# Layer 1's top-k scores one step ahead, and the 64-token attention's masked keys at the head of a body

## The diff under test

There are two parts. First, TensorE and ScalarE do the scores and the copy of top-k step i+1 in step i (steps 0 and 1 both in step 0); VectorE and GpSimd read them in the same step as before. The PSUM plan follows. The wait of a copy keeps its form: copy j waits for the picking and centring of the three-buffers-old item, which for j = i+1 is one step younger than it was. Second, layer 1's A stream has one more step, at position -0.01, ahead of all others of the body. On TensorE, VectorE and ScalarE this step is empty; on GpSimd it is the one that makes `kwin`, since the code there stands before the first yield.

```diff
 def a_uses(l, b):
     if l == 1:
+        yield []
         yield from ([("P", ("wm", 2 * t + p)) for p in range(2)] for t in range(TT))
...
+def scores_at(i):
+
+    return [j for j in ((0, 1) if i == 0 else (i + 1,)) if j < G * TT]
...
     if l == 1:
         for i in range(G * TT + TAIL + 1):
-            fills = [("S", ("ts", i))] if i < G * TT else []
+            fills = [("S", ("ts", j)) for j in scores_at(i)]
...
     if which == "A":
-        return spread(n, 0.05, 0.86)
+        return [-0.01] + spread(n - 1, 0.05, 0.86) if lb[0] == 1 else spread(n, 0.05, 0.86)
...
             def window_attention(l, b):          # TensorE
                 vs = values_of(l, b)
+                yield
                 pe.wait_ge(*is_read("Y", l, b, "v"))
                 pe.wait_ge(kwin_ready.sem, kwin_ready.value(l, b, 1))
...
                 def topk_attention():            # TensorE
                     for i in range(G * TT + TAIL + 1):
-                        if i < G * TT:
-                            g, t = divmod(i, TT)
-                            key = ("R", l, b, "ts", i)
+                        for j in scores_at(i):
+                            g, t = divmod(j, TT)
+                            key = ("R", l, b, "ts", j)
...
             def window_attention(l, b):          # ScalarE
-                for _ in range(TT):
+                for _ in range(1 + TT):
                     yield
...
                     for i in range(G * TT + TAIL + 1):   # ScalarE
-                        if i < G * TT:
-                            if i >= 3:
-                                act.wait_ge(picked.sem, picked.value(l, b, i - 2))
-                                act.wait_ge(centred.sem, centred.value(l, b, i - 2))
-                            copy(srow[:, (i % 3) * HG * LC:(i % 3 + 1) * HG * LC], ("R", l, b, "ts", i),
+                        for j in scores_at(i):
+                            if j >= 3:
+                                act.wait_ge(picked.sem, picked.value(l, b, j - 2))
+                                act.wait_ge(centred.sem, centred.value(l, b, j - 2))
+                            copy(srow[:, (j % 3) * HG * LC:(j % 3 + 1) * HG * LC], ("R", l, b, "ts", j),
                                  slice(0, HG * LC))
...
             def attention(l, b):                 # VectorE
                 if l == 1:
+                    yield
                     for t in range(TT):
```

## The program it belongs to

```python
def _self_attn(h, w_qkv, b_qkv, w_so, b_so):            # layer 1
    qkv = jnp.roll(h @ w_qkv + b_qkv, -SHIFT, axis=1)
    qkv = qkv.reshape(B, nw, WIN, 3, H, D)               # windows of 64
    q, k, v = (qkv[:, :, :, 0], qkv[:, :, :, 1], qkv[:, :, :, 2])
    scores = jnp.einsum('bnqhd,bnkhd->bnhqk', q, k) / jnp.sqrt(jnp.float32(D))
    attn = jax.nn.softmax(scores, axis=-1)
    ...
def _topk_cross_attn(h, ctx, w_q, b_q, w_kv, b_kv, w_co, b_co):
    ...
    scores = jnp.einsum('bqhd,bkhd->bhqk', q, k) / jnp.sqrt(jnp.float32(D))
    top_s, top_i = jax.lax.top_k(scores, TOPK)           # 16 of 77
    attn = jax.nn.softmax(top_s, axis=-1)
    ...
```

## Baseline

| what | before |
|---|---|
| median of 3 runs | 2001.59 us (1999.44 to 2007.0) |
| profiled execution | 2001.97 us, span 1999.8 us, granted clock 0.837 |
| PE (TensorE) busy, whole span | 1580.8 us (79%) |
| DVE (VectorE) busy | 1209.2 us (60%) |
| ACT (ScalarE) busy | 803.4 us (40%) |
| POOL (GpSimd) busy | 301.1 us (15%) |
| 560 to 1140 us, about the four bodies in which R is at layer 1: PE, DVE, ACT, POOL busy | 415.44, 421.11, 195.43, 116.20 us of 580 |

### Profiler output for the unedited kernel

How to read it: one execution, slowest core, us unless ns; L and a number is a source line. 1 busy time by engine, 2 the same in 40 slices (tenths; PEclk the granted TensorE clock), 3 DMA queues, 4 the chain that set the end, 5 groups by cost and what they waited for, 6 DMA issues and landing times.

```text
span 1999.8 us, 26883 instructions
## 1 busy us (share of the span) xinstructions
PE 1580.8 (79%) x9716; PEld 676.6 (34%) x9750; DVE 1209.2 (60%) x4073; ACT 803.4 (40%) x994; POOL 301.1 (15%) x373
## 2 busy tenths in 40 slices
PE   2887889786766666667877888888889898988876
PEld 1222233324344443333432333333233333324243
DVE  3977766415156577686878775757667565653041
ACT  0044446561314234033264364545444354555512
POOL 1001110102021312210211211121212012102020
PEclk8578989897978688677787798999989898999977
DMA  5101010000000000100100201010100102000000
GB/s 200 32 18 50 17 34 1 3 1 1 9 1 26 1 1 17 32 1 1 50 0 1 79 1 50 1 50 1 50 1 12 38 1 50 1 8 6 1 6 6
DMA packets 23370, 42.99 MB, mean 21 GB/s; under 512 B 5883, under 2 KB 16187, under 8 KB 22856
## 3 DMA queue, kind: packets, MB, share of 16 engines
q1 hardware_dynamic: 22664, 36.17, 6.6%
q10 hardware_dynamic: 576, 5.11, 0.6%
HBM read 30.18 MB, written 11.08 MB: 21 GB/s over the span
## 4 chain that ended last, share of the span: by engine, by line
PE 56%; DVE 23%; ACT 9%; issue 8%; POOL 1%; DMA 1%; SPq 1%; ACTq 0%; DVEq 0%; POOLq 0%
PE ps L796 7%; DVE mx L1501 6%; PE ps L814 4%; PE ps L778 4%; PE ps L692 4%; PE ps L869 3%; PE ps L961 3%; PE ps L882 3%; PE ps L950 3%; ACT ptc L1092 3%; PE ps L783 3%; PE ps L873 3%; PE ps L846 2%; PE ps L629 2%; DVE ps L1498 2%
## 5 line engine op out<-in xcount | busy, mean ns | idle before, releaser
L1034 ACT ACTIVATE pt<-ps 128x1024 f32<-128x1024 f32 x384 | 388.8, 1022 | 468.1 <-PE ps L778 277.3
L1501 DVE TENSOR_REDUCE mx<-ps 128x1 f32<-128x512 f32 x512 | 323.0, 684 | 88.3 <-PE ps L692 87.3
L692 PE MATMUL ps<-kstack,qstack 48*128 48x512 bf16 x768 | 223.9, 444 | 67.0 <-DVE mx L1501 29.0
L796 PE MATMUL ps<-pt,vs 128*16 128x512 f32 x1536 | 218.8, 644 | 0.4 <-ACT pt L1034 0.4
L1498 DVE CUSTOM_DVE_ANT_0 ps<-ps,smask 128x512 f32<-128x512 f32 x256 | 171.4, 715 | 69.8 <-PE ps L692 69.6
L778 PE MATMUL ps<-qstack,kstack 51*128 51x512 bf16 x768 | 170.1, 417 | 28.7 <-ACT gact L1113 7.4
L692 PEld LDWEIGHTS ps<-kstack,qstack 48*128 48x128 bf16 x768 | 50.1, 95 | 285.6 <-issue 130.9
L1567 DVE RECIPROCAL mrden<-ps 128x16 f32<-128x16 f32 x64 | 16.3, 255 | 192.2 <-PE ps L814 191.7
L1523 DVE TENSOR_REDUCE cmx<-ps 128x8 f32<-128x616 f32 x96 | 76.2, 797 | 71.5 <-PE ps L846 36.0
L1092 ACT ACTIVATE ptc<-ps,kbias 77x1024 f32<-77x1024 f32 x64 | 67.8, 1105 | 84.2 <-PE ps L882 74.4
L869 PE MATMUL ps<-qT,kwide 32*77 32x512 f32 x384 | 85.6, 661 | 12.1 <-ACT ptc L1092 11.3
(11 more groups left out here) (221 smaller groups left out, 2567.3 us busy)
## 6 DMA issues: line engine op xcount, KB each, us to landing
qk_parts<-split SPq DMA_DIRECT2D x72, 128.0 KB, 2.4
qstack<-qk_parts SPq DMA_DIRECT2D x48, 96.0 KB
kstack<-qk_parts SPq DMA_DIRECT2D x48, 96.0 KB
qstack<-qk_parts SPq DMA_DIRECT2D x48, 64.0 KB
kstack<-qk_parts SPq DMA_DIRECT2D x48, 64.0 KB
w<-in_w ACTq DMA_DIRECT2D x1, 1856.0 KB, 11.7
w<-in_w ACTq DMA_DIRECT2D x1, 1728.0 KB, 17.3
qstack<-qk_parts SPq DMA_DIRECT2D x48, 32.0 KB
```

Source lines behind the costliest of these rows:

```text
L692: pe.matmul(take(*key)[:, :], qstack[r:r + STACK_Q, j * N + t * P:j * N + (t + 1) * P], kstack[r:r + STACK_Q, j * N:(j + 1) * N], start=Tr ...
L796: mm = pe.matmul(ob[o_r:o_r + VS, :], vs[:, (kt * H + hh) * VS:(kt * H + hh + 1) * VS], pt[:, o_p:o_p + N], start=kt == 0, stop=kt == TT - 1)
L1034: act.activation(pt[:, o_p:o_p + 2 * N], bank_of(*key)[:, :], ACT.Exp, scale=SCALE)\
L1501: dve.tensor_reduce(m1, bank[:, :], AX_X, ALU.max).then_inc(*emptied(*key))
```

## On the chip

Change in run time: -3.1%.

The changed kernel takes 1939.35 us (median of 4 runs, 1937.48 to 1943.71) against 2001.11 us beside it. The ratio is 0.9689, with a 95% interval of 0.9672 to 0.9706, so the change gives 62.2 us (58.8 to 65.6).

What follows compares the result with a forecast made beforehand. It took latency in program order, with no engine full, to bound layer 1's bodies. From 2001.6 us it subtracted 20 for the keys and 22 for the lead: about 1960 us, range 1935 to 1988 us.

Steps and rivals of the forecast that it cites:

- The keys: Layer 1 body starts: masked keys made ahead of other GpSimd work end TensorE's stalls at first window scores; 20 us gained.
- the next wait: Behind the first window scores: the wait for the Y stream's normalised rows takes back some of 26 us, leaving 20 gained.
- The lead: Top-k steps: scores and copies one step ahead let VectorE start from a ready copy, bringing selections earlier; some 22 us gained.
- I count under half of the 56.9 us: Top-k: of VectorE's 56.9 us waits for copies, some 22 us gained, as TensorE's window-attention work and later waits stay.
- hold each other in turn: Top-k: VectorE waits 56.9 us for scores' copies, TensorE 46.6 us for VectorE's selection; the two queues alternate in holding.
- The strongest way to the other side: ScalarE's copies wait for second replacements: all 53 us back, keys saving 20, lead nothing, about 2035 us; chance of slower 0.06.

## Afterwards

### Why the prediction was right, and which term was too small

The main cause of the 62 us: in layer 1's top-k steps VectorE no longer stands for ScalarE's copies of the scores. These waits fell from 56.9 to 12.0 us, and with that part of the change alone the kernel took 1959.39 us, 47.1 us less than before (41.3 to 52.9). The rest are the masked keys, made ahead of GpSimd's other work in a body: with them alone it took 1981.75 us, 22.9 us less (19.0 to 26.5).

- **The keys, predicted 20 us, as TensorE's four stalls go and the next wait takes some back: right, at 22.9 us.** TensorE had stood 6.1, 8.0, 7.9 and 4.0 us at a body's first window scores, 26 us in all, for GpSimd's product of the keys, which came behind other work of the body. Made first, the product ended 7 us ahead of its reader. With only the product put back in its old place the four stalls came back, 25.6 us. The next wait took a little, as predicted: in the body of sequence 0 TensorE's wait for the normalised rows behind it grew from 1.0 to 3.2 us.
- **The lead, scores and copies one step ahead, predicted 22 us: the direction was right, the term was mis-sized; it measured 47.1 us alone, and 39 us on top of the keys (62.2 less 22.9).** The step that failed is "I count under half of the 56.9 us", argued from TensorE's work in the window attention that stays. In three of the four bodies the lead alone shortened the body by as much as VectorE's waits fell: 17.6 by 17.6, 10.8 by 10.2, 7.0 by 7.1 us; in the third it was 4.4 by 9.3 us. VectorE, idle for 16 to 38% of a body before, still set its pace in these steps: TensorE stood for VectorE's selection (46.6 us before, 29.7 after), so time given to VectorE reached TensorE as well.
- **What held the copies: told in half.** The prediction took the queues of TensorE and VectorE to hold each other in turn, and left out that ScalarE's order holds the copies. The window attention goes in rounds: TensorE's scores, then ScalarE's exponentials of them. In each of the four rounds of the first body ScalarE stood 4 to 5 us for TensorE with the round's exponentials in front and the next copy behind them, while the scores for that copy stood behind the same round on TensorE and were done 0.1 to 0.9 us before the copy started; 20.7 of the 25.7 us of VectorE's waits in that body came at these four places. With scores and copy both a step ahead VectorE works through one more step meanwhile, and the four waits fell to 5.0 us. With the score matmuls ahead and only the copies put back for two sequences, the kernel took 1974.71 us and VectorE's waits in these two bodies were 39.6 us, as much as before (39.0). So the lead had to reach both queues. The fourth body has no such rounds; what held its copies, 8.6 us in all, was not followed. The queues are kept in order: the Trainium skill, "TensorE: Matmul & The Clock Gate", section "Architectural detail: the array is 16× 32×32, not 1× 128×128", says that the queues of ScalarE and VectorE are strictly first in, first out; the trace agrees, with a copy that starts only as the second exponential ahead of it ends, 0.9 us after its scores were done.
- **The strongest way to the other side, 53 us back as copies wait for one of three buffers: it did not happen.** The wait that it named did appear, 25.0 us on ScalarE, but with a fourth buffer it fell to 0.4 us and the kernel took 1941.85 us, the same time. So nothing behind that wait on ScalarE was needed at once.
- **The range, 1935 to 1988 us, held the 1939.35 us**, near its lower end: the sum of 1960 us missed by 20.7 us, most of it the lead's term. The prediction gives no reason for the lower end, so that it reached far enough is in part luck.

### What to carry to other kernels

When an engine waits for a short copy, look at what stands in front of that copy in its own engine's queue, and at what stands in front of the copy's input in its producer's. If both stand behind the same block of other work, both have to go ahead of it; here moving the input alone gave nothing. A wait of the engine that sets the pace of a loop can be worth its full length though the engine is busy for only 62 to 84% of the time, as in three of the four bodies here; compare the body's length with the wait, not the busy shares. A new wait that the reordering brings cost nothing here; a kernel without that wait, as with the fourth buffer, shows it.

### What the runs showed of the hardware

The granted clock of TensorE rose in the body of sequence 0 from 0.76 to 0.83, and the same 660 matmuls were busy for 75.08 instead of 84.72 us, though only waits were taken out. With the lead alone it was 0.80 and 74.29 us, with the keys alone 0.78 and 82.69 us. How much of the 62 us came through the clock was not separated: TensorE's busy time fell by 18.0 us in all, and the waits that went, 44.9 us for the copies and 26 us for the keys, are together already more than the gain.
